# Probabilities times values in three reduced-precision passes, with scores in halves and one landing buffer for weights

## What was changed

`PV` becomes three matmuls in fp32r: high values with high probabilities, low values with high probabilities, high values with low ones. A new step `V_SPLIT` (`V0`, `V1`) makes the two parts of the values once per group. `TURN` now involves both engines each time: ScalarE copies the bank to `pt_h`, then VectorE writes the rest to `pt_l`; on the diagonal VectorE first multiplies 128 columns by the triangle in the bank. Scores of tiles 4 to 7 are two halves of equal width instead of 512 columns and a rest. The raw weights share one room in SBUF, so their loads follow each other's splits.

```diff
-        "R2 S3 M3 T0 T1 T2 T3 E3 s0 P0 m0 R3 P1 N2 N3 Wkv s1 P2 e0 Qgate P3 m1 r0 e1 r1 C n0 n1 O"
+        "R2 S3 V0 V1 M3 T0 T1 T2 T3 E3 s0 P0 m0 R3 P1 N2 N3 Wkv s1 P2 e0 Qgate P3 m1 r0 e1 r1 C n0 n1 O"
...
+def spread(i):
+    w = (i + 1) * P
+    return [(0, 0, w)] if w <= 512 else [(0, 0, w // 2), (512, w // 2, w // 2)]
...
-        w_raw = {"kv": sb("wkv_raw", [P, CT, 2 * D]), "q": sb("wq_raw", [P, CT, GD])}
+        w_room = sb("w_room", [P, CT * GD])
...
-        pt = sb("pt", [P, RING, QW])
+        pt_h, pt_l = (sb(f"pt_{n}", [P, RING, QW], F32R) for n in "hl")
...
 # TensorE, SCORES
-                    for a in range(0, (i + 1) * P, 512):
-                        w = min(512, (i + 1) * P - a)
+                    for at, a, w in spread(i):
...
 # TensorE, PV
-                    pe.matmul(o_bank[:, a:], v_sb[g][:, j, :], pt[:, n % RING, a:], start=(n == 0), stop=False,
-                              skip_group_check=True).then_inc(sems["pv"], 1)
+                    for k, (v, prob) in enumerate(((v_h, pt_h), (v_l, pt_h), (v_h, pt_l))):
+                        last = pe.matmul(o_bank[:, a:], v[:, j, :], prob[:, n % RING, a:], start=(n == 0 and k == 0), stop=False,
+                                         skip_group_check=True)
+                    last.then_inc(sems["pv"], 1)
...
 # ScalarE, TURN
-                if name == "TURN" and not is_diagonal(step[1][2], step[3]):
+                if name == "TURN":
+                    (g, h, u), n, j = step[1:]
+                    a = max(j - UNIT * u, 0) * P
                     pt_free(act, tally, step)
-                    copy(pt[:, step[2] % RING, :], bank[:, :])
+                    if is_diagonal(u, j):
+                        wait("ring_dve", 1)
+                    copy(pt_h[:, n % RING, a:], bank[:, a:])
...
 # VectorE, TURN
-                if name == "TURN" and is_diagonal(step[1][2], step[3]):
+                if name == "TURN":
                     (g, h, u), n, j = step[1:]
-                    a = (j - UNIT * u) * P
-                    pt_free(dve, tally, step)
-                    dve.tensor_tensor(pt[:, n % RING, a:], bank[:, a:], tri[:, 0:QW - a], ALU.mult).then_inc(sems["ring_dve"], 1)
+                    a = max(j - UNIT * u, 0) * P
+                    if is_diagonal(u, j):
+                        dve.tensor_tensor(bank[:, a:a + P], bank[:, a:a + P], tri[:, :], ALU.mult).then_inc(sems["ring_dve"], 1)
+                    wait("ring_act", 1)
+                    dve.tensor_tensor(pt_l[:, n % RING, a:], bank[:, a:], pt_h[:, n % RING, a:].bitcast(F32), ALU.subtract).then_inc(sems["ring_dve"], 1)
```

More of the change, by code:

```diff
@@ L67, in is_diagonal, with halves_of @@
     return j >= UNIT * u
+def spread(i):
+    w = (i + 1) * P
+    return [(0, 0, w)] if w <= 512 else [(0, 0, w // 2), (512, w // 2, w // 2)]
+def halves_of(bank, i):
+    w = (i + 1) * P
+    if w <= 512:
+        return bank[:, 0:w]
+    return bank[:, :].rearrange("p (a w) -> p a w", a=2)[:, :, 0:w // 2]
 SLOTS = {
     (0, 0): (
-        "R2 S3 M3 T0 T1 T2 T3 E3 s0 P0 m0 R3 P1 N2 N3 Wkv s1 P2 e0 Qgate P3 m1 r0 e1 r1 C n0 n1 O"
+        "R2 S3 V0 V1 M3 T0 T1 T2 T3 E3 s0 P0 m0 R3 P1 N2 N3 Wkv s1 P2 e0 Qgate P3 m1 r0 e1 r1 C n0 n1 O"
     ),
@@ L142, in named_step @@
              "KG": ("KG_TURN", og), "ST": ("STATE", og), "Wo": ("WO_SPLIT", g),
-             "OA": ("OUT_PROJ", 0, g), "OB": ("OUT_PROJ", 1, g)}
+             "V": ("V_SPLIT", g), "OA": ("OUT_PROJ", 0, g), "OB": ("OUT_PROJ", 1, g)}
     if name in of_next_group:
@@ L196, in left @@
             return True
-        if name in ("TURN", "PV", "CARRY", "O_SPLIT", "WO_SPLIT", "OUT_PROJ"):
+        if name in ("TURN", "PV", "CARRY", "O_SPLIT", "WO_SPLIT", "OUT_PROJ", "V_SPLIT"):
             return True
@@ L213, in counts @@
     if name == "TURN":
-        return {"ring_full": 1, ("ring_dve" if is_diagonal(step[1][2], step[3]) else "ring_act"): 1}
+        return {"ring_full": 1, "ring_act": 1, "ring_dve": 2 if is_diagonal(step[1][2], step[3]) else 1}
     if name == "STATE":
@@ L217, in counts @@
     return {
-        "W_SPLIT": {"w_act": 1, "w_dve": 1},
+        "W_SPLIT": {"w_act": 1, "w_dve": 1}, "V_SPLIT": {"v_act": 1, "v_dve": 1},
         "XT": {"ring_full": 1, "ring_act": 1, "ring_dve": 1}, "KV": {"ring_full": 1, "ring_act": 2},
@@ L235 @@
 PRODUCED = {
-    "tensor": ("ring_full", "scores", "pv", "o_full"), "scalar": ("ring_act", "exp", "o_act", "k_act", "q_act", "w_act", "split_act", "wo_act"),
-    "vector": ("ring_dve", "state_hop", "row_max", "row_recip", "k_dve", "q_dve", "w_dve", "wo_dve"), "gpsimd": ("norm", "k_pool", "q_pool", "split_pool"),
+    "tensor": ("ring_full", "scores", "pv", "o_full"), "scalar": ("ring_act", "exp", "o_act", "k_act", "q_act", "w_act", "v_act", "split_act", "wo_act"),
+    "vector": ("ring_dve", "state_hop", "row_max", "row_recip", "k_dve", "q_dve", "w_dve", "v_dve", "wo_dve"), "gpsimd": ("norm", "k_pool", "q_pool", "split_pool"),
 }
@@ L274, in attention @@
         gate_ends = sb("gate_ends", [P, 2])
-        tri = sb("tri", [P, QW])
+        tri = sb("tri", [P, P])
         neg = sb("neg", [P, P], BF16)
@@ L279, in attention @@
         xt_h, xt_l = (sb(f"xt_{n}", [P, CT, T], F32R) for n in "hl")
-        w_raw = {"kv": sb("wkv_raw", [P, CT, 2 * D]), "q": sb("wq_raw", [P, CT, GD])}
+        w_room = sb("w_room", [P, CT * GD])
+        w_raw = {"kv": w_room[:, 0:CT * 2 * D].rearrange("p (c n) -> p c n", c=CT), "q": w_room[:, :].rearrange("p (c n) -> p c n", c=CT)}
+        wo_raw = w_room[:, CT * 2 * D:].rearrange("p (h n) -> p h n", h=PAIR)
         w_h, w_l = ({k: sb(f"w{k}_{n}", [P, CT, 2 * D if k == "kv" else GD], F32R) for k in w_raw} for n in "hl")
-        wo_raw = sb("wo_raw", [P, PAIR, C])
         wo_h, wo_l = (sb(f"wo_{n}", [P, PAIR, C], F32R) for n in "hl")
@@ L293, in attention @@
         u_sum = sb("u_sum", [P, D])
-        v_sb = [sb(f"v{g}", [P, NT, D]) for g in range(2)]
+        v_sb = sb("v", [P, NT, D])
+        v_h, v_l = (sb(f"v_{n}", [P, NT, D], F32R) for n in "hl")
         q_gate = sb("q_gate", [P, NT, D])
@@ L303, in attention @@
         q_soft = sb("q_soft", [P, NT, D])
+        first_wq = q_rot[:, :, :].rearrange("p (c i) d -> p c (i d)", c=CT)
         q_max, q_sum, q_rec = (sb(f"q_{n}", [P, NT]) for n in ("negmax", "sum", "rec"))
@@ L380, in last_group, with raw_weights @@
             return isinstance(b, int) and p is not None and (b, p, g) == (B - 1, PAIRS - 1, 1)
+        def raw_weights(kind, p):
+            return first_wq if kind == "q" and p is None else w_raw[kind]
         LOADS = {"kv": 2 * 16, "q": 16}
@@ L394, in load_kv, with load_q @@
                     sp.dma_start(w_raw["kv"][:, :, k * D:(k + 1) * D], w[:, bass.ds(kv * D, D)].rearrange("(c p) n -> p c n", p=P)).then_inc(w_in["kv"], 16)
-            def load_q(kv):
-                sp.dma_start(w_raw["q"][:, :, :], wq[:, bass.ds(kv * GD, GD)].rearrange("(c p) n -> p c n", p=P)).then_inc(w_in["q"], 16)
+            def load_q(kv, dst=w_raw["q"]):
+                sp.dma_start(dst, wq[:, bass.ds(kv * GD, GD)].rearrange("(c p) n -> p c n", p=P)).then_inc(w_in["q"], 16)
             def load_o(kv, pair):
@@ L417, in _ @@
             sp.wait_ge(x_in, 2 * 16)
-            load_q(0)
+            load_q(0, first_wq)
             for dst, src in (
@@ L424, in _ @@
                 sp.dma_start(dst, src).then_inc(const_in, 16)
-            sp.wait_ge(sems["w_dve"], 1 + n_start["w_dve"])
+            load_o(0, 0)
+            sp.wait_ge(sems["w_dve"], 1 + 1)
             load_kv(1)
-            load_q(1)
-            load_o(0, 0)
             sp.dma_start(xs[:, :, :], x.rearrange("(i p) c -> p i c", p=P)).then_inc(xs_in, 16)
@@ L435, in loads @@
                     made("w_dve", b, p, g, 1)
+                    made("wo_dve", b, p, g, 1)
+                    load_q(p * 2 + 1 if g == 0 else next_group)
+                    made("w_dve", b, p, g, 2)
+                    load_o(p * 2 + g, 1)
                     load_kv(then)
[L437 to L440, removed]
                     made("wo_dve", b, p, g, 2)
@@ L452, in _ @@
                 loads(B - 1, p, B - 1, p * 2 + 2)
-            for g, kv, pair in ((0, KV - 2, 1), (0, KV - 1, 0), (1, KV - 1, 1)):
-                made("wo_dve", B - 1, PAIRS - 1, g, 2 - pair)
-                load_o(kv, pair)
+            made("w_dve", B - 1, PAIRS - 1, 0, 1)
+            made("wo_dve", B - 1, PAIRS - 1, 0, 1)
+            load_q(KV - 1)
+            made("w_dve", B - 1, PAIRS - 1, 0, 2)
+            load_o(KV - 2, 1)
+            made("wo_dve", B - 1, PAIRS - 1, 0, 2)
+            load_o(KV - 1, 0)
+            made("wo_dve", B - 1, PAIRS - 1, 1, 1)
+            load_o(KV - 1, 1)
             made("ring_full", B - 1, PAIRS - 1, 1)
@@ L529, in handle @@
                     for i in range(4 - r):
-                        last = pe.matmul(bank[:, i * D:(i + 1) * D], k_soft[:, 4 * r + i, :], v_sb[g][:, 4 * r + i, :],
```

(59 more changed lines are left out.)

## The computation

```python
# attention: 16 heads of 128, 4 key/value groups, 1024 tokens, 2 batches, 256 channels
q, k, v = x @ Wq, x @ Wk, x @ Wv; g = k
# gated linear attention: S = S * exp(log_sigmoid(g) / 16) + softmax(k) v^T; o_gla = softmax(q) S
# causal softmax attention on rotated q and k
attn = softmax(where(causal, (rope(q) @ rope(k).T) * D ** -0.5, min))
y = attn @ v
x = layernorm(x + (0.5 * y + 0.5 * o_gla) @ Wo)
x = layernorm(x + experts(x))      # 8 experts, top 2, and a shared one
```

## The kernel as it stood

| what | value |
|---|---|
| time, median of 3 (range) | 1425.83 us (1425.72 to 1426.16) |
| profiled execution, its span | 1427.95 us, 1426.1 us |
| busy over the span: TensorE, VectorE, ScalarE, GpSimd | 1351.2, 832.8, 791.7, 751.3 us |
| busy in the 180 us from 600 to 780: the same four | 178.16, 116.61, 112.05, 103.28 us |
| granted TensorE clock from 600 to 780 | 1.00 |

### Its profile

How to read it: one execution, slowest core, us unless ns; L and a number is a source line. 1 busy time by engine, 2 the same in 40 slices (tenths; PEclk the granted TensorE clock), 3 DMA queues, 4 the chain that set the end, 5 groups by cost and what they waited for, 6 DMA issues and landing times. The chain is left out here.

```text
span 1426.1 us, 24355 instructions
## 1 busy us (share of the span) xinstructions
PE 1351.2 (95%) x8276; PEld 1105.6 (78%) x8276; DVE 832.8 (58%) x1617; ACT 791.7 (56%) x1964; POOL 751.3 (53%) x532
## 2 busy tenths in 40 slices
PE   6599999999999999999999999999999689999997
PEld 5478878877887888788878887887877567788886
DVE  2666666675657664856576756667675445333333
ACT  4467557664756575667566755766555254423232
POOL 0566556655656565655565655765665234523232
PEclk9799999999999999999999999999999899999999
DMA  5000001000000100000001000000002100000000
GB/s 168 1 16 16 9 1 45 16 9 8 10 16 9 38 23 1 9 16 15 9 1 45 16 8 1 8 1 9 1 8 104 55 1 1 16 0 16 1 15 15
DMA packets 22956, 27.05 MB, mean 19 GB/s; under 512 B 3489, under 2 KB 20257, under 8 KB 22449
## 3 DMA queue, kind: packets, MB, share of 16 engines
q1 hardware_dynamic: 22832, 25.47, 5.6%
HBM read 23.37 MB, written 2.10 MB: 18 GB/s over the span
## 5 line engine op out<-in xcount | busy, mean ns | idle before, releaser
L882 POOL TENSOR_TENSOR probs<-probs,row_rec 128x128 f32<-128x128 f32 (+7 forms) x256 | 325.3, 1281 | 266.6 <-DVE row_rec L808 266.6
L594 PE MATMUL o_bank<-pt,v 128*128 128x512 f32 (+3 forms) x768 | 293.6, 494 | 0.0
L705 ACT ACTIVATE probs<-s_bank,row_negmax 128x128 f32<-128x128 f32 (+7 forms) x256 | 189.0, 738 | 104.5 <-DVE row_negmax L803 103.6
L803 DVE TENSOR_REDUCE row_negmax<-s_bank 128x1 f32<-128x128 f32 (+7 forms) x256 | 191.3, 749 | 74.8 <-PE s_bank L567 74.2
L579 PE MATMUL ring<-ident,probs 128*128 128x128 f32 x1152 | 181.8, 275 | 4.1 <-DVE pt L813 3.1
L579 PEld LDWEIGHTS ring<-ident,probs 128*128 128x128 f32 x1152 | 135.9, 142 | 46.6 <-issue 34.3
L563 PE MATMUL s_bank<-k_th,q_th 128*128 128x512 f32 (+3 forms) x384 | 165.7, 431 | 3.8 <-issue 2.2
L594 PEld LDWEIGHTS o_bank<-pt,v 128*128 128x128 f32 x768 | 128.6, 192 | 39.9 <-issue 27.8
L813 DVE TENSOR_TENSOR pt<-ring,tri 128x512 f32<-128x512 f32 (+3 forms) x256 | 117.1, 481 | 50.1 <-PE ring L585 49.7
L563 PE MATMUL s_bank<-k_tl,q_th 128*128 128x512 f32 (+3 forms) x384 | 134.5, 350 | 0.0
L563 PE MATMUL s_bank<-k_th,q_tl 128*128 128x512 f32 (+3 forms) x384 | 134.1, 349 | 0.0
(11 more groups left out here) (189 smaller groups left out, 3364.9 us busy)
## 6 DMA issues: line engine op xcount, KB each, us to landing
k_room<-_attn_hidden_states_dram SPq DMA_DIRECT2D x8, 512.0 KB, 4.7
wq_raw<-in_L_attn_Wq_dram SPq DMA_DIRECT2D x8, 512.0 KB, 3.9
wo_raw<-in_L_attn_Wo_dram SPq DMA_DIRECT2D x16, 256.0 KB, 2.7
xs<-_attn_hidden_states_dram SPq DMA_DIRECT2D x1, 2048.0 KB, 10.6
out_dram<-z SPq DMA_DIRECT2D x4, 512.0 KB, 3.1
q_room<-in_up_dram SPq DMA_DIRECT2D x1, 1792.0 KB, 7.8
k_room<-in_up_dram SPq DMA_DIRECT2D x1, 1792.0 KB, 11.7
down_raw<-in_down_dram SPq DMA_DIRECT2D x1, 1792.0 KB, 7.0
```

The lines of the kernel that those rows point to most:

```text
L594: pe.matmul(o_bank[:, a:], v_sb[g][:, j, :], pt[:, n % RING, a:], start=(n == 0), stop=False, skip_group_check=True).then_inc(sems["pv"], 1)
L705: act.activation(probs[i][:, :], s_bank[t % 2][:, 0:(i + 1) * P], ACT.Exp, bias=neg_max[:, i:i + 1], accum_out=row_sum[:, i:i + 1]).then_i ...
L803: dve.tensor_reduce(neg_max[:, i:i + 1], s_bank[t % 2][:, 0:(i + 1) * P], AX.X, ALU.max, negate=True).then_inc(sems["row_max"], 1)
L882: pool.tensor_tensor(probs[i][:, :], probs[i][:, :], row_rec[:, i:i + 1].to_broadcast([P, (i + 1) * P]), ALU.mult).then_inc(sems["norm"], 1)
```

## Timing with the edit

The kernel now needs 19.5% more time.

The changed kernel takes 1704.79 us (median; 1698.0 to 1707.74) against 1425.83 before: the ratio is 1.195, with a 95% interval of 1.191 to 1.199. That is 279 us slower, where the upper end of the forecast range, 1495, was 69 us slower.

The account below looks back on a forecast made before the run. The prediction took TensorE to bound the attention. From 1425.8 us it took off 43 of TensorE work and added 67 of new TensorE waits, giving 1450; it said 1448 us, range 1398 to 1495.

Parts of the forecast that it names:

- VectorE in lockstep with ScalarE: In the attention's turns: VectorE comes close to being full, standing still in diagonal turns while ScalarE copies, up to 0.59 us.
- the new waits, put at 67 us: TensorE in the attention: three ring banks are not enough where four turns stand in a row, 67 us in all.
- 9 us or more of new VectorE time in a head: VectorE, per head: 4.9 us of masks and wide subtractions, plus another 4 us or more of standing still and handovers.
- 11 us of idle time before: VectorE before the change: about 11 us idle in a head of 33 us, part of it forced by waits for scores.
- 2.1 us a head: New TensorE waits where four turns stand in a row: 1.5 us in unit 0 and 0.6 in unit 1.
- 43 us less on TensorE: TensorE in the attention: about 37 us less from the products with the values, 6 us from even halves of scores.
- 0.72 against 0.86 us: A 512-column product with the values on TensorE: three fp32r passes take 0.72 us, the product before 0.86.
- the halved scores: Scores in the attention: even halves spare the costly narrow rest of tiles 4 and 5, an estimated 6 us.
- The landing buffer: The shared room for raw weights: no visible cost, since its loads have tens of microseconds.

## Looking back

### Why the prediction was wrong

The forecast was slower, 1448 us in a range from 1398 to 1495, and it measured 1704.8. The direction was right, and it named VectorE in lockstep with ScalarE; but it priced only TensorE's waits for banks, and far too low.

**The main cause.** The turns now keep VectorE four times as long as before, and VectorE executes a fixed list strictly in order. In the attention the turns took 117 us of VectorE before, and 470 us after: 74 for the masks, 213 for the subtractions and 183 standing idle for ScalarE's copies. Everything behind a turn in the list, the row maxima and the reciprocals of the row sums, comes later, and with it the exponentials, the division on GpSimd and the next turns on TensorE. With the turns alone put back to one engine (the three passes kept, the low part left out) the kernel took 1429.5 us, so the new turns account for 275 us. In that kernel, 346 us of idle VectorE work after the turns, with the banks already released, brought it to 1598.3 us. So time in VectorE's list alone, with no bank held for it, costs 169 us, the larger part of the 275; VectorE was kept a little longer there than in the change (498 us against 470, waits for ScalarE's copies included). The rest goes with the longer use of banks or of ScalarE: a second copy by ScalarE in place of VectorE's subtraction, with VectorE left free, took 1535.2 us, 106 more than the old turns. How those 106 divide between the banks and ScalarE's own list was not measured apart. But with the diagonal done by VectorE alone, the turns took 488 us of VectorE, and ScalarE had no more to do than in the kernel with idle work. Beyond that kernel it had banks held to the end of each turn, a product that waits for the low part, and 31 us more of VectorE work. It took 1690.8 us, 92 more. This points at the banks without proving it.

VectorE's account shows where it went. It sums its busy time in the attention and, from its list of waits after the first 70 us, its waits for ScalarE and for TensorE:

| kernel | busy | waits for ScalarE | waits for TensorE | sum | attention |
|---|---|---|---|---|---|
| before | 716 | 120 | 240 | 1076 | 1120 |
| three passes, old turns | 734 | 124 | 221 | 1079 | 1125 |
| the same with idle VectorE work | 1006 | 143 | 95 | 1244 | 1290 |
| the change | 893 | 334 | 125 | 1352 | 1400 |

The difference to the last column is 44 to 48 us each time, so little is left out. An engine's work and waits always fill its time, so the table shows where the loss went; that the turns cause it is shown by the runs above. From old to new turns, work grew by 159 us and waits for ScalarE by 210; only 96 us of it went into former waits for TensorE. 159 + 210 - 96 = 273, the loss.

**First step that failed: the new waits, put at 67 us.** The prediction compared 9 us or more of new VectorE time in a head with 11 us of idle time before, concluded that VectorE comes close to full, and then priced only TensorE's waits where turns stand in a row: 2.1 us a head. The 11 us were not free to fill. Of 345 us of waits in the attention (old turns), 86 to 126 us were filled in the three kernels whose turns keep VectorE 470 us or more (its waits for TensorE fell from 221 to between 95 and 135), 3 to 4 us a head. The added time was 159 + 210 = 369 us, 11.5 a head, so even there the forecast of 9 or more was low: the work was as forecast (159 us, 5.0 a head, against 4.9), the waits for ScalarE were 6.6 instead of 4. 11.5 less 3 is 8.5 us a head, 273 us in 32 heads, against the 67 of the forecast. On TensorE the waits for ring banks that VectorE's subtraction had yet to release come to 134 us by themselves; it also waits 46 us for the exponentials and 18 us for the low part of the probabilities, for which the sum had no term.

**Second step: 43 us less on TensorE.** Three passes were priced by the distance of two passes in the middle of a group, 0.24 us, so 0.72 against 0.86 us. The trace after has 0.33 + 0.23 + 0.23 = 0.79 us, for the first pass after other work costs 0.1 us more. With old turns and new passes TensorE's busy time in the attention fell by 23 us, not 43 (the part of the halved scores in it was not measured alone), and the kernel gained nothing, because TensorE waited 30.5 us in eight places, each behind a split of the values that stands in front of the turns in VectorE's list. The split had no term in the sum.

**A step that was not taken at all: a waiting TensorE can become slower.** The changed kernel and the one with old turns have matmuls of the same number and shapes in the attention, but TensorE is busy 1150.0 us against 1052.6. After two waits of 1.79 and 1.06 us (TensorE was busy 2.15 of the 5 us from 720) the granted clock is down. Windows of the changed kernel (us, then busy time and instructions of TensorE, its weight loads, VectorE, ScalarE and GpSimd, then the clock):

```profile
715.00:720.00 5.00, 5.00 (x37) 4.14 (x35) 4.45 (x5) 4.17 (x12) 5.00 (x5) 1.00 0.00 0
720.00:725.00 5.00, 2.15 (x11) 1.76 (x11) 4.04 (x8) 2.46 (x5) 5.00 (x3) 0.77 0.00 0
725.00:730.00 5.00, 4.18 (x19) 3.69 (x17) 2.48 (x7) 1.30 (x4) 0.22 (x1) 0.54 0.00 0
```

and two neighbouring passes of 512 columns before and after the fall, from its timeline:

```profile
712.87 0.39 PE L621 MATMUL o_bank<-pt_h,v_l 128*128 128x512 f32 x1
...
713.10 0.40 PE L621 MATMUL o_bank<-pt_l,v_h 128*128 128x512 f32 x1
...
724.90 0.63 PE L621 MATMUL o_bank<-pt_h,v_l 128*128 128x512 f32 x1
...
725.33 0.63 PE L621 MATMUL o_bank<-pt_l,v_h 128*128 128x512 f32 x1
```

At the full clock the second starts 0.23 us after the first, and at 0.54, close to the lower of the two levels (1.2 of 2.4 GHz), 0.43 us after it. The Trainium skill, "TensorE: Matmul & The Clock Gate", section "HAM oscillation — how this bites in real kernels", describes a kernel whose matmuls start each stretch at the lower clock because of the wait for DMA before it. The trace agrees in that the clock fell behind waits, here for VectorE, with 0.43 against 0.23 us; it doesn't fall after every wait (behind one of 0.72 us, up to 714.21, the stretches to 720 stay at 1.00). How much of the 97 us more busy time is the clock, and how much the dearer first pass after a wait, was not measured apart; and it is part of the 275 us, not beside it, since TensorE's waits make up the rest (250 us of idle time in the attention against 72).

**What held.** The landing buffer, the halved scores and the experts bring no visible loss: the kernel with all three, the three passes and old turns stands at 1429.5 us, and none of TensorE's waits in its attention is put down to weights. They were not run one by one. That the product's form is not what decides was also seen: with the new turns and one fp32 matmul in place of the three passes the kernel took 1698.6 us. And one explanation fell on the way. Handovers between engines as such are not the cause: with the diagonal done by VectorE alone, no handover in it, the kernel took 1690.8 us; a diagonal turn still kept VectorE 1.45 us, now all of it work. Leaving out the mask, which takes 74 us of work and about 90 us of waits from VectorE, gave 1533.4 us.

A new order of the list, with the row maxima and exponentials ahead of the turns, was not tried; how much of the loss it would give back is open.

### What to carry to other kernels

Idle time of an engine that runs a fixed list is not room: before adding work to it, ask which of its waits can really shrink (here 86 to 126 of 345 us did), and count time in which it stands for another engine's part as if it were work. Move work off the busiest engine only with the whole step priced on each engine it touches: here 23 us of TensorE work saved came with 159 us more work and 210 us more waits for ScalarE on VectorE. And price a pass by how it stands in the kernel, behind other work, not by its distance in a long group.

### What was not expected of the hardware

The same VectorE subtraction can take three times as long. The split of the key and value weights, 512 columns with both inputs in SBUF, in the changed kernel (duration in ns, least, median and greatest):

```profile
L793 DVE TENSOR_TENSOR wkv_l<-w_room,wkv_h x8: 681/2162/2167, 11.6 to 1112.1; 128x512 fp32r<-128x512 f32 x8
```

and in the kernel with old turns:

```profile
L789 DVE TENSOR_TENSOR wkv_l<-w_room,wkv_h x8: 671/674/681, 11.7 to 901.3; 128x512 fp32r<-128x512 f32 x8
```

In the changed kernel it falls together with GpSimd's division of the probabilities:

```profile
771.59 1.89 POOL L928 TENSOR_TENSOR probs<-probs,row_rec 128x1024 f32<-128x1024 f32 x1 [7.87 <-DVE row_rec L848]
...
771.87 2.16 DVE L793 TENSOR_TENSOR wkv_l<-w_room,wkv_h 128x512 fp32r<-128x512 f32 x1 [0.36 <-ACT wkv_h L707]
```

VectorE's subtraction ends 0.55 us after GpSimd's operation ends, at 774.03 and 773.48: it seems to have waited for it and then run, while GpSimd's next operation, from 773.44, had already begun. The Trainium skill, "SBUF — State Buffer", section "Who interferes with whom", says that a VectorE instruction with two SBUF inputs contends with a GpSimd instruction that reads SBUF. The trace agrees: 2.16 against 0.67 us here, and 3.76 us for the two splits of the values beside GpSimd's 3.55, while the turns' subtractions, which read one input from PSUM, take 0.69 us at most for 512 columns. So a step that shifts in time can change its price.
